# Four-layer graph network: GpSimd waits for a chunk's gathers to land before it begins the next chunk

### Which function is being tuned?

```python
h = relu(layernorm(x))                                   # before each layer
# layer 0, attention: h @ W weighted per edge
p = exp(e - m[dst]); alpha = p / segment_sum(p, dst)[dst]
x = x + segment_sum((h @ W)[src] * alpha[:, None], dst) + bias
# layer 1, softmax over all edges, four heads
logits = (Q[:, src] * K[:, dst]).sum(-1) / scale; alpha = softmax(logits, axis=1)
agg = segment_sum(Q[:, src] * alpha[..., None], dst)     # then a small dense part, added to x
# layer 2, edge filter
ef = ssp(linear(ssp(linear(edge_attr, W_e1, b_e1)), W_e2, b_e2))   # ssp: softplus(x) - log 2
agg = segment_sum(linear(h, W_node, b_node)[src] * ef, dst)        # then a small dense part
# layer 3, plain sum
agg = segment_sum(h[src], dst)
x = x + relu((h + agg) @ W1 + b1) @ W2 + b2
```

### What was edited?

After the eight gathers of a chunk GpSimd waits until all eight have landed, and only then goes on to the next chunk. The wait stands in `gather_in_order`, which all four edge stages use. The chunks that `first_turn` gathers ahead have no such wait. The increment of `idx_seen` goes with the wait and nothing waits for it.

```diff
             if r == count - 1 and ahead:
                 copy_indices(pool, m, turn + 1, 1 - b, ahead, idx_ready)
             gather_chunk(pool, m.rows[r], m.idx[b][:, r * C:(r + 1) * C], s.gathered[r], table)
+            pool.wait_ge(s.gathered[r], (turn + 1) * 16 * C)
+            pool.sem_inc(s.idx_seen, 1)
```

### What does the profiler show before the change?

How to read it: one execution, slowest core, us unless ns; L and a number is a source line. 1 busy time by engine, 2 the same in 40 slices (tenths; PEclk the granted TensorE clock), 3 DMA queues, 4 the chain that set the end, 5 groups by cost and what they waited for, 6 DMA issues and landing times. The chain is left out here.

```text
span 6114.7 us, 68395 instructions
## 1 busy us (share of the span) xinstructions
PE 3565.5 (58%) x17818; PEld 3002.9 (49%) x17819; DVE 2141.6 (35%) x5593; ACT 1127.5 (18%) x1604; POOL 3224.7 (53%) x3336
## 2 busy tenths in 40 slices
PE   4556655666567777777767476666666523333334
PEld 2555555555356666666666345444444323322333
DVE  5822222222443333333335355454544500000002
ACT  3000000000120011001126254444444400000001
POOL 1556666665335555555520266666666266666663
PEclk8555555555655555555569576677676755555556
DMA  3411111111422222122110222222222211111111
GB/s 114 141 45 42 43 43 43 41 43 38 126 83 56 57 56 55 54 56 56 53 43 1 78 81 82 77 78 76 78 76 76 61 48 44 46 45 44 46 46 46
DMA packets 257180, 369.44 MB, mean 60 GB/s; under 512 B 57486, under 2 KB 177221, under 8 KB 257093
## 3 DMA queue, kind: packets, MB, share of 16 engines
q0 software_dynamic: 100352, 205.72, 12.1%
q1 hardware_dynamic: 156745, 162.74, 8.9%
HBM read 329.23 MB, written 39.00 MB: 60 GB/s over the span
## 5 line engine op out<-in xcount | busy, mean ns | idle before, releaser
L698 POOL DMA_INDIRECT m_rows<-table,m_idx x3136 | 3067.5, 978 | 1768.2 <-issue 930.4
L922 PE MATMUL e_agg<-e_weights,m_rows 128*128 128x16 f32 x1568 | 459.1, 373 | 421.8 <-DMA table<-m_rows 217.7
L922 PEld LDWEIGHTS e_agg<-e_weights,m_rows 128*128 128x128 f32 x1568 | 424.1, 329 | 475.9 <-issue 475.9
L923 PE MATMUL e_agg<-e_weights,m_ones 128*128 128x32 f32 x1568 | 480.8, 398 | 29.3 <-issue 29.1
L692 PE MATMUL e_agg<-m_zeros 1*128 1x128 bf16 (+2 forms) x392 | 158.3, 404 | 567.4 <-DVEq L965 492.7
L983 PE MATMUL e_agg<-e_onehot,m_rows 128*128 128x16 f32 x1568 | 351.8, 374 | 215.5 <-DMA m_rows<-table,m_idx 197.0
L983 PEld LDWEIGHTS e_agg<-e_onehot,m_rows 128*128 128x128 f32 x1568 | 342.0, 330 | 227.2 <-issue 224.4
L923 PEld LDWEIGHTS e_agg<-e_weights,m_ones 128*128 128x128 f32 x1568 | 429.2, 333 | 11.6 <-issue 11.5
L1300 PE MATMUL e_agg<-e_weights,m_rows 128*128 128x64 f32 x1568 | 356.5, 421 | 86.6 <-DVE e_weights L1417 60.0
L1300 PEld LDWEIGHTS e_agg<-e_weights,m_rows 128*128 128x128 f32 x1568 | 338.6, 328 | 134.7 <-issue 134.7
L963 DVE TENSOR_TENSOR m_acc<-m_acc,e_agg 128x128 f32 x98 | 28.3, 288 | 1040.1 <-remote 824.3
(11 more groups left out here) (261 smaller groups left out, 5092.4 us busy)
## 6 DMA issues: line engine op xcount, KB each, us to landing
m_rows<-table,m_idx POOLq DMA_INDIRECT x3136
e_edge<-edge_T SPq DMA_DIRECT2D x98, 512.0 KB
lu_place<-lo_dram SPq DMA_DIRECT2D x49, 512.0 KB, 3.7
e_key<-key_dram SPq DMA_DIRECT2D x98, 256.0 KB
key_dram<-key_out SPq DMA_DIRECT2D x13, 1024.0 KB
table<-m_rows SPq DMA_DIRECT2D x39, 256.0 KB, 2.3
x_dram<-m_x SPq DMA_DIRECT2D x2, 3328.0 KB, 13.2
m_x<-x_in SPq DMA_DIRECT2D x6, 768.0 KB, 7.4
```

The lines of the kernel that those rows point to most:

```text
L698: pool.indirect_dma_start(rows[:, t, :], None, table, bass.IndirectOffsetOnAxis(ap=idx[:, t:t + 1], axis=0)).then_inc(arrived, 16)
L922: pe.matmul(to[:, 0, cols], s.rows[at.r][:, t, :], both[:, t, 0, :], start=False, stop=False)
L923: ins = pe.matmul(to[:, 1:3, cols], m.ones[:], both[:, t, :, :], start=False, stop=(t == C - 1))
```

### How long did it take before?

| | |
|---|---|
| median of 3 runs | 6087.47 us (6081.66 to 6105.28) |
| profiled execution, its own time | 6116.45 us |
| its span in the trace | 6114.7 us |
| GpSimd busy | 3224.7 us, 53% |
| TensorE busy (matmul) | 3565.5 us, 58% |
| VectorE busy | 2141.6 us, 35% |
| ScalarE busy | 1127.5 us, 18% |
| gathers, one of them on GpSimd | 3136, 978 ns |

### Faster or slower?

Change in run time: +0.41%.

| | before | with the change |
|---|---|---|
| median, 16 runs each | 6105.57 us | 6134.03 us |
| range | 6081.66 to 6126.24 | 6111.29 to 6141.89 |
| ratio to the kernel before | | 1.0041, 95% interval 1.0029 to 1.0054 |
| span of the profiled execution | 6114.7 us | 6137.4 us |

The kernel became slower by 0.4%. One of the 17 runs behind 6096.19 us was in a slow state (6956.11 us); the ratios leave it out.

What follows compares the result with a forecast made beforehand. GpSimd's gathers were taken to pace the kernel only in part, with idle waits for free buffers in every stage. Sum +10, attention -35, filter half of up to -155, softmax 0: about -100 us, giving 5990 us, range 5880 to 6330.

Steps and rivals of the forecast that it cites:

- The direction: Whole kernel: faster by over 0.5%, chance 0.54; slower by over 0.5% had chance 0.35.
- within 0.5%: Whole kernel: time within 0.5% of the kernel before, chance 0.11.
- the stalls end when the gathers fall silent: Edge stages: some 1.7 us of silence behind every chunk lets the stalled engine through, a turn falling to 47 us.
- the price of the silence: GpSimd, each chunk: from 10.0 to about 11.7 us, a turn of four from 40 to about 47 us.
- The term was +10 us: Sum stage: a turn goes from 46.6 to 47 us, +10 us over 24 turns.
- the forecast change (-100 us): Whole kernel: the sum, attention, filter and softmax stages together give about -100 us.
- the gain in attention and filter: Attention: turn of 48.4 us falls to 47, -35 us; filter: turn of 53.5 us, up to -155, half counted.
- the softmax stage: Softmax stage: turn of 57 us already pauses some 4.5 us behind each chunk, so the wait hides: 0.
- what is held up: Stalled engines in the edge stages: a steady train of gathers holds up their instruction supply, as a guess; no size.

Runs made afterwards that it cites:

- the 17 runs behind 6096.19 us: The kernel before, unchanged, timed again beside a group of follow-up experiments; median 6096.19 us.

### Why was the prediction wrong?

The prediction was 5990 us, range 5880 to 6330, some 1.6% under the 6087.47 us that I had. The kernel became 0.4% slower (6134.03 against 6105.57 us). The range held the time, but it is 450 us wide and two errors of opposite sign met in it. The direction was wrong, and the outcome fell into the band "within 0.5%", which had the smallest chance, 0.11.

**The main cause.** GpSimd was silent in every turn of four chunks already before the change: while it issued gathers without a break TensorE's signals stayed away, no buffer was freed, and GpSimd had to stop when its ring of four row buffers was full. The change replaces this silence by one of its own that is longer in the sum stage. Without the change a turn there is 40.0 us of gathers and 6.6 us of silence, with it 40.0 and 9.6 us on average. Over the stage GpSimd's pauses beyond the usual 0.30 us add up to 156 us before and 226 us after. These 70 us are the growth of the stage. It went from 1132.0 to 1202.8 us, by 70.8 us, which is more than all the other stages gave back. With the wait left out in that stage alone it was 1132.7 us again and the kernel took 6054.77 us against 6096.19 us before, 0.7% faster.

**Right: the stalls end when the gathers fall silent.** With the wait behind every chunk VectorE's stalls of up to 34 us in the sum stage vanished, and its addition began 0.14 us after the matmuls in all 98 chunks (median 13.2 us before). With a filled pause of 2.65 us and no wait for the landing the same happened. With a wait that made no silence the stalls stayed: 819 us of VectorE's waits without a visible releaser against 824 us before.

**Wrong: the price of the silence.** The prediction took 1.6 us from the end of the last gather to TensorE's start, added 0.1, and made a turn of 47 us out of it: +10 us over the sum stage, if the stalls ended. TensorE still starts 1.65 us after the last gather's end with the change, but GpSimd itself gets to its next gather only 2.4 us after it, and 2.6 to 2.9 us after it once a turn. In every third turn a pause of 1.87 us behind a first gather comes on top, 11 us over the stage. A turn of the sum stage is 1202.8 / 97 x 4 = 49.6 us on average. The term was +10 us and measured +70.8 us. This alone is 61 us of the 128 us between the forecast change (-100 us) and the measured one (+28 us).

**Wrong: the gain in attention and filter.** For the attention stage I expected 48.4 us to fall to 47 and -35 us. It gave -5.4 us: GpSimd's two pauses of 4.9 and 4.4 us a turn became four waits of some 2.4 us, and a turn of 48.7 us on average became one of 48.5 us. For the filter stage I expected -78 us as the mean of none and 155. It gave -5.0 us, and 16 us before its first sums. Besides the pauses, a chunk's gathers take 10.9 us there on average, before and after, and not 10.0, since single gathers stretch from 0.94 to up to 1.9 us. With four waits a turn is 52.9 us on average, and it was 53.1 us before. The room was there, though: with one or two waits a turn the stage took 1180.1 and 1190.9 us, and GpSimd's pauses of over 0.8 us in it fell from 229.5 to 128.9 and 137.4 us. With the four waits of the change they are 262.6 us.

**Left out: the softmax stage.** The prediction said 0. With the four waits it took 1340.5 and 1330.8 us in two kernels, against 1363 to 1384 us in the four kernels without a silence there. So the wait gave at least 22 us there, 29.7 us between the traces of before and after, and 16 us in the passage behind it. Why is not shown. Without these gains, which the prediction did not have, the time would by this sum have come out near 6180 us.

**What counted was the sum of the silences in a turn.** The prediction treated a silence as something that either is long enough or not. In the sum stage additions that came 30 us late and more, one a turn in the kernel before, came only after 5.4 to 7.2 us of silence, in one piece or in two. It is not a fixed need of every late signal: in the kernel before, an addition that came 12.8 us late came in the middle of a train of gathers, and with two waits a turn one that came 20.7 us late had had a single silence of 2.47 us. What stayed the same was the total: GpSimd's pauses of over 0.8 us in the stage were 163.4 us without a wait, 160.2 with one a turn and 163.9 with two, and the stage 1132.0, 1130.2 and 1124.6 us, because the pauses at the full ring shrank by what the waits gave. With four waits a turn no pause at the full ring was left to shrink, and the total rose to 257.1 us. Three were not tried.

**Wrong: what is held up.** I guessed the supply of instructions. VectorE with a loop of eight chunks in place of four, half as many jumps, left the sum stage at 1131.8 us with its 24 pauses at the full ring, and in the kernel before no instruction packet moved between 4920 and 5940 us, while 22 of these pauses came and went. What the trace shows is that TensorE's increments of its semaphore come up to 31 us after its matmuls' recorded ends, two of them 0.17 us apart some 6.3 us into a pause of the gathers, and that VectorE starts 0.13 us behind the first. In a turn of the filter stage TensorE's matmuls themselves came up to 1.9 us apart. Why an unbroken train of gathers delays TensorE's signals, and not noticeably the gathers' own, is not shown by any run here.

**Open.** A kernel in which GpSimd waited for the chunk before, so that the waits made no silence, was also 0.4% slower (6120.7 against 6096.19 us), with no stage in which its trace shows it beyond chance. A part of the change's +0.4% may be of that kind. The loss in the sum stage and its return when the wait was left out there do not depend on it.

### What carries over to other kernels?

When an engine resumes only after another has stopped issuing gathers, count the silence that the kernel has already and compare it with the silence that a wait would make, per loop turn; only the difference is gain or loss. A wait for a landing can cost the engine that waits more than the delay of the consumer shows: here GpSimd's next gather came 2.4 us after the last one's end, 2.1 us later than usual, and TensorE started 1.65 us after it. Look for the fewest waits that do the work: two a turn gave 1.45% here where four cost 0.4%. Leave the wait out where its silence would be longer than the one that it replaces.

### What did the runs show of the hardware that I had not expected?

While GpSimd issues gathers every 1.25 us without a break, the semaphore increments of TensorE's matmuls arrive late: in the sum stage 13.2 us (median) and up to 31.2 us between the matmuls' end and the addition that waits for it, and 0.14 us when 2.4 us of silence follow every eighth gather. The landings kept their time meanwhile, since TensorE began a chunk's matmuls 1.6 us after its last gather. The longest delays, 30 us and more, ended only after 5.4 to 7.2 us of silence, which could be given in pieces. Delays of up to 16 us also ended amid the gathers, without any silence. In a turn of the filter stage TensorE's own matmuls started up to 1.9 us apart under the gathers, where nine before them had taken 1.18 us together. No instruction packet moved while all this happened in the sum stage (4920 to 5940 us).
